# Value products of two attention steps in one TensorE block, and attention outputs packed to 16 partitions per head

## The chip, the cores and the metric

One core of a Trainium2 chip runs the whole program. The metric is the time of one execution on the device in microseconds, median of the runs. The core has five engines that work from one program, each through its own queue in order: PE (TensorE), DVE (VectorE), ACT (ScalarE), POOL (GpSimd) and SP, which here only issues DMAs. They are kept in step by semaphores that are written out by hand.

## The reference

A transformer block on 4 sequences of 2048 tokens, width 256, in fp32. First adaptive layer norm, then causal attention with 16 heads of 16 elements, an output projection, a gated residual, a second layer norm, and a mixture of 16 experts (4 per token) with one shared expert:

```
h = layernorm(x) * (1 + ca) + sa
scores = q @ k^T / 4, causal;  attn = softmax(scores);  out = attn @ v        (per head, 16 elements)
x = x + ga * (out.reshape(B, T, 256) @ out_w + out_b)
h = layernorm(x) * (1 + cb) + sb
x = x + gb * moe(h)
```

## The kernel before, in words

The work has three stretches. The first makes q, k and v and stores them to DRAM, q and k as three bf16 parts each (until about 347 us in the profile). The second is attention with the output projection and the routing beside it (347 to 2287 us). The third is the experts and the final sum (2287 to 3340 us).

**The plan.** `plan()` (L117) writes one list of items, `o.items`. Every engine's program walks the whole list and emits its own part of each item, so the list sets the order of work on all engines at once, and a semaphore wait ties one engine's part to another's. Items that are due later go into `late` with a count of steps (`tick`, L198).

**Attention.** It runs over 16 groups `g` (a sequence `g // 4` and four of its heads, `g % 4`), and in each over 40 steps `i`, `STEPS[i] = (c, kt)`: query chunk `c` of 512 tokens, key tile `kt` of 128. A chunk has 4, 8, 12 or 16 steps; its last four are diagonal, with 512, 384, 256 and 128 queries left. A step has these parts:

- `st` (L944, matmul L956), one per head `j`: scores, 98 rows by 128 keys by up to 512 queries, into PSUM banks 0 to 3. Heads 0 and 1 make half `p = 0`, heads 2 and 3 half `p = 1`. An `st` waits until the exponential of the same half of the step before has read its banks (L954).
- `exp` (L1499, L1506), one per half: ACT reads two banks, 1024 columns in a full step, and writes one of `NP` SBUF buffers `P` (4 KB per partition each). It waits until the value product of the buffer's last owner is done. On diagonal steps POOL cuts the buffer to the causal part (L1623).
- `pv` (L960, L975): the value product. Four fp32 matmuls, one per head, each with 17 columns of V as weights (16 and a column of ones for the denominator), write to partitions 32j to 32j+16 of PSUM bank 7. They address four different 32-column strips of the array; the trace shows each as two instructions, four side by side. `pv` runs two steps behind `st`: `pend` holds the steps that still wait for it.
- `max` (L927, matmuls L934 and for the causal mask L937; reduction L1338 on DVE): row maxima for the group after this one, 160 per group, through PSUM banks 4, 5 and 6 in turn. Each `max` waits until DVE has freed the bank of the third one before. `neg` and `nturn` (L943, L1342 to L1353, L1603) turn and store them.

The list of a step (L282 to L305), `one()` being the next `max` item of the four or so that a step has:

```
o("st", g, i, 0)
one()
o("st", g, i, 1)
o("exp", g, i, 0)
one()
if len(pend) == 2:
    values(*pend.pop(0))
one()
o("st", g, i, 2)
one()
o("st", g, i, 3)
o("exp", g, i, 1)
while done < want:
    one()
```

**The end of a chunk.** After a chunk's last `pv`, `oc` (L1507) copies bank 7 to one of two buffers `osb` on ACT. SP brings the denominators to 128 partitions (L758), DVE inverts them (L1372), SP stores them and loads them back spread over 32 partitions per head (L764, L769), and POOL multiplies (`on`, L1632), which writes `ON[:, gi, 512c:512c+512]`: 32 partitions for each head, 16 of them used, and four such tiles `gi` for 16 heads.

**Output projection.** `project(b)` (L206) goes over the 16 token tiles of a sequence in seven stages: `o_load`, `o_proj` (L978, matmul L987: four fp32 matmuls of 256 columns, one per `gi`, against `wo_s` of [128, 4, 256] with zero rows where `ON` has no data), `o_x1`, `o_stat`, `o_h2`, `o_turn` (L997), `o_logits` (L1008). It is pumped at two items per step in every group with `g % 4 == 3`, at four in the group after it; the last sequence is finished beside the experts. An `o_proj` is put in the list only after the `on` of the fourth group. Routing (`route`, many small DVE instructions) and the scatter (indirect DMAs on POOL) of the first half of the tokens run in groups 8 to 15.

Of the kernel before, what the change touches and what calls it, by code (L numbers as in the profile page):

```python
# [7 lines left out]
F32 = mybir.dt.float32  # L8
# [24 lines left out]
XT, PT_, NP, XI, XS, YG, RB, XQ = 3, 3, 5, 5, 6, 3, 8, 6  # L33
# [83 lines left out]
def plan():  # L117
# [153 lines left out]
    for g in range(16):  # L271
# [10 lines left out]
        for i in range(40):  # L282
# [13 lines left out]
            if len(pend) == 2:  # L296
# [86 lines left out]
def program(nc, x, wqk, wv, bqk, bv, wo, ob, gw, gbias, w13, w2, cT, wmod, ropec, ropes, consts, fconst, out):  # L383
# [14 lines left out]
    with ExitStack() as ctx:  # L398
# [10 lines left out]
        wo_s = A("wo_s", [128, 4, 256], F32)  # L409
# [12 lines left out]
        osb = A("osb", [128, 2, 512], F32)  # L422
# [21 lines left out]
        on_at = A.at  # L444
        ON = A("ON", [128, 4, T], F32)
# [6 lines left out]
        P = A("P", [128, NP, 2, 512], F32)  # L452
        assert A.at <= int(nc.sbuf_usable_end)
# [25 lines left out]
        bv_s = A_("bv_s", [128, 4], F32)  # L479
        bvB = A_("bvB", [128, 4, 128], F32)  # L480
# [35 lines left out]
        A.at = on_at  # L516
        acc = A("acc", [128, MT, 256], F32)
        assert A.at <= qo_at
# [140 lines left out]

        y_bank = {n: 6 if n < NI[0] or (n - NI[0]) % 2 == 0 else 7 for n in range(len(jobs))}  # L660
# [5 lines left out]
        def _(sync):  # L666
# [11 lines left out]
            for name, *at in o.items:  # L678
# [54 lines left out]
                elif name == "attend":  # L733
# [13 lines left out]
                    for k in (0, 1):  # L747
                        sync.dma_start(KO[96:98, k, :, :], KO[96:98, 2, :, :]).then_inc(s["l_ones"], 16)
                    sync.dma_start(gw_s[:, :, :], gw.rearrange("(k p) n -> p k n", p=128)).then_inc(s["l_rt"], 16)
                    sync.dma_start(fc_s[:, :], fconst).then_inc(s["l_rt"], 16)  # L750
                    sync.dma_start(gbB[:, :], gbias.partition_broadcast(128)).then_inc(s["l_rt"], 16)
                elif name == "oc":
# [5 lines left out]
                    sync.dma_start(d16[:, k, :], osb[16:113:32, k, :].rearrange("p (a f) -> p a f", f=16)).then_inc(s[f"l_d{k}"], 16)  # L758
                elif name == "inv":
# [8 lines left out]
                    for j in range(4):  # L768
                        sync.dma_start(rden[32 * j:32 * j + 32, k, :], rd_d[n, j].partition_broadcast(32)).then_inc(s[f"l_rd{k}"], 16)  # L769
                elif name == "o_load":  # L770
                    b, t = at
                    i = 16 * b + t
                    if t == 0:
# [3 lines left out]
                        sync.dma_start(gaB[:, :], mod_d[0, b].partition_broadcast(128)).then_inc(s["l_ga"], 16)  # L777
# [976 lines left out]
```

## Time and profile before

| | us |
|---|---|
| Runs shown | 3339.4, 3339.41, 3346.43 (median 3339.41) |
| The profiled execution, its own time | 3341.71 |
| Its span, first to last instruction | 3339.90 |
| PE busy | 3049.6 (91%) |
| DVE busy | 2285.6 (68%) |
| ACT busy | 1603.4 (48%) |
| POOL busy | 1317.3 (39%) |

PE is matmuls, PEld the loading of their weights, which runs beside them. A matmul's row lasts longer than the stretch between its start and the next one's start, since matmuls are pipelined: the starts tell what one costs. PEclk is the granted share of PE's clock, 1.00 being 2.4 GHz and 0.50 being 1.2 GHz. "PE busy" overstates what PE does by the tails of its pipeline.

### The profile page before, as it was taken

To read this page: it belongs to the slowest core of one execution; us is meant where nothing else is said; L and a number is where in the kernel's file an instruction comes from. 1 tells how busy PE (TensorE), PEld (TensorE's weight loads), DVE (VectorE), ACT (ScalarE), POOL (GpSimd) and SP (SyncE) were. 2 spreads that over 40 slices of the span, in tenths; PEclk is the share of its full clock that TensorE was granted. 3 is DMA by queue.
4 is the path that set the end of the run, shared out by engine and by line. 5 is a ranking of instruction groups with operands and counts; after the bars stand their busy time and mean duration, and the time that the engine had idled before them with its cause. 6 is when DMAs were issued, how large, how long until landed. Compare 5 with 4: busy or idle time off the path is not lost.

```text
span 3339.9 us, 50303 instructions
## 1 busy us (share of the span) xinstructions
PE 3049.6 (91%) x17106; PEld 1493.2 (45%) x17108; DVE 2285.6 (68%) x4981; ACT 1603.4 (48%) x2593; POOL 1317.3 (39%) x1684
## 2 busy tenths in 40 slices
PE   7777599999999999999999899997899999999998
PEld 4433133334433334333333433334666666666665
DVE  8788388887788887799987787822562223444487
ACT  3322456665466655465655466674333333333333
POOL 6756111224521124321126657633206644333275
PEclk9899799999999999899999999998999999999999
DMA  5832622222312232321223434234226655454486
GB/s 169 199 110 85 121 34 55 50 54 55 89 38 38 55 65 54 73 47 30 48 53 110 112 89 132 86 120 111 87 89 209 208 168 153 146 148 142 128 238 197
DMA packets 280103, 350.21 MB, mean 105 GB/s; under 512 B 58968, under 2 KB 236776, under 8 KB 279592
## 3 DMA queue, kind: packets, MB, share of 16 engines
q1 hardware_dynamic: 248972, 271.79, 31.4%
q0 software_dynamic: 30208, 71.87, 7.2%
q10 hardware_dynamic: 672, 3.34, 0.4%
q8 instruction: 141, 2.31, 0.3%
q14 instruction: 110, 0.90, 0.1%
HBM read 206.51 MB, written 139.21 MB: 104 GB/s over the span
## 4 chain that ended last, share of the span: by engine, by line
PE 68%; DVE 17%; POOL 4%; issue 4%; DMA 3%; ACT 2%; SPq 1%; POOLq 0%; DVEq 0%; ACTq 0%
PE PB L934 13%; PE PB L975 13%; PE PB L1037 12%; PE PB L956 10%; DVE mx L1338 10%; PE PB L1064 8%; PE PB L987 3%; PE PB L1050 2%; PE PB L1026 2%; POOL yg L1686 1%; PE PB L937 1%; PE PB L905 1%; DMA KO<-qk_parts 1%; DVE xn L1291 1%; DMA yg<-y_slots,sidu 1%
## 5 line engine op out<-in xcount | busy, mean ns | idle before, releaser
L1338 DVE TENSOR_REDUCE mx<-PB 128x1 f32<-128x512 f32 (+3 forms) x2560 | 1406.0, 602 | 253.1 <-PE PB L937 153.1
L1506 ACT ACTIVATE P<-PB 128x1024 f32<-128x1024 f32 (+3 forms) x1280 | 1101.0, 895 | 772.5 <-PE PB L956 769.2
L934 PE MATMUL PB<-KO,QO 96*128 96x512 bf16 (+3 forms) x2560 | 896.9, 356 | 87.4 <-DVE mx L1338 53.1
L956 PE MATMUL PB<-QO,KO 98*128 98x512 bf16 (+3 forms) x2560 | 820.0, 352 | 15.3 <-DVE PB L1363 11.6
L975 PE MATMUL PB<-P,V 128*17 128x512 f32 (+3 forms) x5120 | 601.5, 542 | 18.5 <-POOL P L1623 18.2
L934 PEld LDWEIGHTS PB<-KO,QO 96*128 96x128 bf16 x2560 | 250.2, 98 | 756.3 <-DVE mx L1338 505.2
L1037 PE MATMUL PB<-W,xT 128*128 (+1 forms) x1400 | 520.6, 495 | 19.9 <-issue 19.4
L1623 POOL TENSOR_SCALAR_AFFINE_SELECT P<-P 128x256 f32<-128x256 f32 x512 | 207.8, 415 | 559.7 <-ACT P L1506 555.2
L1430 DVE TENSOR_TENSOR ha<-sl,PB 128x192 f32<-128x192 f32 x350 | 123.7, 353 | 432.4 <-ACT sl L1551 431.9
L1064 PE MATMUL PB<-W,haT 96*128 (+1 forms) x1400 | 366.5, 384 | 16.5 <-DVE yo L1438 14.8
L1686 POOL DMA_INDIRECT yg<-y_slots,sidu x256 | 246.4, 963 | 340.9 <-DVE acc L1422 175.7
L956 PEld LDWEIGHTS PB<-QO,KO 98*128 98x128 bf16 x2560 | 242.8, 100 | 246.5 <-ACT P L1506 92.4
L1037 PEld LDWEIGHTS PB<-W,xT 128*128 128x128 f32 x1400 | 241.5, 193 | 124.1 <-issue 32.2
L1551 ACT ACTIVATE sl<-PB 128x192 f32<-128x192 f32 x350 | 115.9, 331 | 353.5 <-PE PB L1037 353.5
L1558 ACT ACTIVATE haT<-PB 96x256 f32<-96x256 f32 x350 | 133.0, 380 | 296.6 <-PE PB L1050 295.2
L1064 PEld LDWEIGHTS PB<-W,haT 96*128 96x128 f32 x1400 | 240.4, 191 | 41.6 <-issue 20.0
L937 PE MATMUL PB<-m,identb 128*128 128x128 bf16 x1024 | 228.9, 224 | 0.0
L1673 POOL DMA_INDIRECT x_slots<-Rsg,sidu x172 | 167.0, 971 | 70.1 <-issue 43.3
L1603 POOL DMA_DIRECT2D QO<-nh x128 | 66.7, 523 | 290.0 <-DVE nh L1353 288.1
L975 PEld LDWEIGHTS PB<-P,V 128*17 128x17 f32 x5120 | 85.7, 95 | 200.6 <-issue 163.3
L1438 DVE COPY yo<-PB 128x256 f32<-128x256 f32 x286 | 120.9, 423 | 62.0 <-PE PB L1064 53.6
L1026 PEld LDWEIGHTS PB<-ident,xq 128*128 128x128 f32 x700 | 99.4, 142 | 122.0 <-issue 65.7
(157 smaller groups left out, 2851.6 us busy)
## 6 DMA issues: line engine op xcount, KB each, us to landing
xq<-x_slots SPq DMA_DIRECT2D x286, 128.0 KB, 2.4
y_slots<-yo SPq DMA_DIRECT2D x286, 128.0 KB, 1.7
qk_parts<-pt SPq DMA_DIRECT2D x192, 128.0 KB, 2.4
KO<-qk_parts SPq DMA_DIRECT2D x96, 256.0 KB, 4.8
rden<-rden_rows SPq DMA_DIRECT2D x256, 64.0 KB
QO<-qk_parts SPq DMA_DIRECT2D x16, 768.0 KB, 7.9
v_rows<-vst SPq DMA_DIRECT2D x16, 544.0 KB, 3.4
V<-v_rows SPq DMA_DIRECT2D x16, 544.0 KB, 6.0
```

The source lines that it names most:

```text
L934: mm = pe.matmul(PB[:, bank, 0:n], QO[0:96, k3, j, 128 * t:128 * t + 128], KO[0:96, k3, j, 512 * kc:512 * kc + n], start=True, stop=True)
L937: mm = pe.matmul(PB[:, bank, n - 128:n], identb[:, :], m1[:, :], start=False, stop=True, skip_group_check=True)
L956: mm = pe.matmul(PB[:, j, 0:n], KO[0:98, k3, j, 128 * kt:128 * kt + 128], QO[0:98, k3, j, q0:q0 + n], start=True, stop=True)
L975: mm = pe.matmul(PB[32 * j:32 * j + 17, 7, c0:512], V[:, g % 2, kt, 17 * j:17 * j + 17], P[:, pbuf(g, i, j // 2), j % 2, 0:n], start=kt == ...
L1026: mm = pe.transpose(PB[:, k, 128 * f:128 * f + 128], xq[n % XQ][:, 128 * f:128 * f + 128], ident[:, :])
L1037: mm = pe.matmul(PB[:, 2 + k, 0:2 * I], xT[:, k, f, :], W13[f][:, expert(n), :], start=f == 0, stop=f == 1)
L1064: mm = pe.matmul(PB[:, bank, 0:256], haT[:, k, f, :], W2[f][:, expert(n), :], start=f == 0, stop=f == 1)
L1338: dve.tensor_reduce(mx[:, j, t, kc:kc + 1], PB[:, u.bank[item], 0:n], AX.X, ALU.max).then_inc(s["mx"], 1)
L1506: act.activation(P[:, pbuf(g, i, p), :, 0:n], PB[:, 2 * p:2 * p + 2, 0:n], ACT.Exp, scale=0.25).then_inc(s["exp"], 1)
L1623: pool.affine_select(out=P[:, k, :, 0:128], in_=P[:, k, :, 0:128], compare_op=ALU.is_ge, fill=0.0, base=0, pattern=[[0, 2], [1, 128]], cha ...
L1673: pool.indirect_dma_start(xg_d[p][:, :], bass.IndirectOffsetOnAxis(sidu[:, i, j:j + 1], 0), hs[k], None).then_inc(s[f"w_s{p}{k}"], 16)
L1686: pool.indirect_dma_start(yg[:, k, j, :], None, y_d[p][:, :], bass.IndirectOffsetOnAxis(sidu[:, i, j:j + 1], 0)).then_inc(s[f"l_yg{k}"], 16)
```

## The change

- A step pops value products only when three are pending, and then two of them, one behind the other. So a block of value products stands in every second step, with two steps' products in it, and `pv` runs two and three steps behind `st`.
- `NP`, the number of exponential buffers, goes from 5 to 9.
- `on` multiplies in place, in `osb`, which has three buffers now. A new item `pack`, one step later, copies the 16 used partitions of each head to their place in an `ON` of [128, 2, T] with four DMAs on SP, 32 KB each. `oc` waits for the pack of the chunk three before.
- `o_proj` has two matmuls for each token tile in place of four, with `wo_s` of [128, 2, 256]. It comes after the `pack` of the fourth group. The same holds for the one product of the value bias with `wo_s` at the start.
- Some loads share semaphores (`l_att`, `l_mods`), `ON` and `acc` lie elsewhere in SBUF.

```diff
-XT, PT_, NP, XI, XS, YG, RB, XQ = 3, 3, 5, 5, 6, 3, 8, 6
+XT, PT_, NP, XI, XS, YG, RB, XQ, OS = 3, 3, 9, 5, 6, 3, 8, 6, 3
...
-                    while stages[d] == "o_proj" and not o.has("on", b, 3, (it - d) // 4):
+                    while stages[d] == "o_proj" and not o.has("pack", b, 3, (it - d) // 4):
...
             late.append([10, [("on", g // 4, g % 4, c)]])
+            late.append([11, [("pack", g // 4, g % 4, c)]])
...
-            if len(pend) == 2:
+            if len(pend) == 3:
+                values(*pend.pop(0))
                 values(*pend.pop(0))
...
-        osb = A("osb", [128, 2, 512], F32)
+        osb = A("osb", [128, OS, 512], F32)
...
-        ON = A("ON", [128, 4, T], F32)
...
+        ON = A("ON", [128, 2, T], F32)
...
+        packed = {n: (s[f"w_on{n % OS}"], 64 * (n // OS + 1)) for n in range(64)}
...
+                elif name == "pack":
+                    b, gi, c = at
+                    n = 4 * (4 * b + gi) + c
+                    q.wait_ge(s["on"], n + 1)
+                    if b:
+                        q.wait_ge(s["proj"], o.n("o_proj", b - 1, 4 * c + 3))
+                    for j in range(4):
+                        row = 64 * (gi % 2) + 16 * j
+                        sync.dma_start(ON[row:row + 16, gi // 2, 512 * c:512 * c + 512],
+                                       osb[32 * j:32 * j + 16, n % OS, :]).then_inc(s[f"w_on{n % OS}"], 16)
...
-                    q.wait_ge(s["on"], o.n("on", b, 3, t // 4))
+                    for gi in range(4):
+                        q.wait_ge(*packed[4 * (4 * b + gi) + t // 4])
...
-                    for gi in range(4):
-                        mm = pe.matmul(PB[:, bank, 0:256], ON[:, gi, 128 * t:128 * t + 128], wo_s[:, gi, :], start=gi == 0, stop=gi == 3)
+                    for k in (0, 1):
+                        mm = pe.matmul(PB[:, bank, 0:256], ON[:, k, 128 * t:128 * t + 128], wo_s[:, k, :], start=k == 0, stop=k == 1)
...
-                    if n >= 2:
-                        q.wait_ge(s["on"], n - 1)
-                    act.activation(osb[:, n % 2], PB[:, 7, :], ACT.Copy).then_inc(s["oc"], 1)
+                    if n >= OS:
+                        q.wait_ge(*packed[n - OS])
+                    act.activation(osb[:, n % OS], PB[:, 7, :], ACT.Copy).then_inc(s["oc"], 1)
...
-                    if b:
-                        q.wait_ge(s["proj"], o.n("o_proj", b - 1, 4 * c + 3))
-                    pool.tensor_tensor(ON[:, gi, 512 * c:512 * c + 512], osb[:, n % 2], rden[:, n % 2], ALU.mult).then_inc(s["on"], 1)
+                    pool.tensor_tensor(osb[:, n % OS], osb[:, n % OS], rden[:, n % 2], ALU.mult).then_inc(s["on"], 1)
```

## Rows read from the trace of the kernel before

**Rows 1.** The page: the chain that ended last, by engine.

```profile
PE 68%; DVE 17%; POOL 4%; issue 4%; DMA 3%; ACT 2%; SPq 1%; POOLq 0%; DVEq 0%; ACTq 0%
```

**Rows 2.** Windows: groups 1, 3, 4, 9, 11, 15, then the experts; columns in the first line.

```profile
core 0: us, PE busy (x) PEld busy (x) DVE busy (x) ACT busy (x) POOL busy (x), PEclk, DMA share, GB/s
492.80:599.60 106.80, 104.32 (x710) 36.50 (x710) 90.56 (x176) 69.58 (x84) 22.30 (x46) 1.00 0.24 47
706.40:834.80 128.40, 125.07 (x814) 52.89 (x813) 101.50 (x217) 72.92 (x90) 45.13 (x78) 1.00 0.29 64
834.80:970.40 135.60, 128.96 (x830) 55.43 (x829) 106.07 (x232) 74.12 (x94) 52.63 (x91) 0.96 0.28 62
1455.80:1573.20 117.40, 108.12 (x710) 35.50 (x709) 110.17 (x229) 70.02 (x84) 23.77 (x44) 1.00 0.23 42
1690.50:1826.20 135.70, 127.50 (x814) 52.44 (x815) 110.45 (x252) 73.11 (x90) 58.92 (x92) 1.00 0.37 92
2191.60:2286.70 95.10, 90.66 (x602) 33.48 (x600) 12.20 (x45) 72.02 (x91) 41.64 (x73) 1.00 0.37 120
2286.70:3339.90 1053.20, 966.47 (x4333) 668.85 (x4322) 492.93 (x1307) 354.17 (x1065) 416.82 (x447) 0.98 0.53 159
```

**Rows 3.** Waits in group 1 (492.8 to 599.6 us): total us, times, longest us.

```profile
ACT P L1506 <- PE PB L956: 36.4, 40, 1.6
...
DVE mx L1338 <- PE PB L937: 8.3, 13, 2.5
```

**Rows 4.** Timeline of a full step of group 1: start us, us.

```profile
577.00 0.38 PE L934 MATMUL PB<-KO,QO 96*128 96x512 bf16 x1
...
577.31 1.05 PE L975 MATMUL PB<-P,V 128*17 128x512 f32 x8
...
578.29 0.23 PE L934 MATMUL PB<-KO,QO 96*128 96x128 bf16 x1
...
578.86 0.60 PE L956 MATMUL PB<-QO,KO 98*128 98x512 bf16 x2
579.01 1.94 SPq L769 DMA_DIRECT2D rden<-rden_rows  x4
579.27 1.94 ACT L1506 ACTIVATE P<-PB 128x1024 f32<-128x1024 f32 x2 [1.05 <-PE PB L956]
```

**Rows 5.** Timeline at the end of attention: the last two value products, then the experts' first microseconds.

```profile
2286.10 0.85 PE L975 MATMUL PB<-P,V 128*17 128x256 f32 x16
...
2303.61 1.71 SPq L769 DMA_DIRECT2D rden<-rden_rows  x4
2307.16 1.26 POOL L1632 TENSOR_TENSOR ON<-osb,rden 128x512 f32<-128x512 f32 x1 [20.76 <-DMA rden<-rden_rows]
...
2309.95 0.47 PE L997 MATMUL PB<-ident,h2t 128*128 128x128 f32 x1 [12.98 <-POOL h2t L1657]
```

**Rows 6.** Timeline of two steps in group 15, which has no maxima.

```profile
2233.30 1.05 PE L975 MATMUL PB<-P,V 128*17 128x512 f32 x8
...
2235.25 1.05 PE L975 MATMUL PB<-P,V 128*17 128x512 f32 x8
```

**Rows 7.** Timeline: one output projection; lines: all of them in group 3.

```profile
747.93 1.89 PE L987 MATMUL PB<-wo_s,ON 128*128 128x256 f32 x8
...
749.66 0.38 PE L956 MATMUL PB<-QO,KO 98*128 98x512 bf16 x1
...
L987 PE MATMUL PB<-wo_s,ON 128*128 128x256 f32 x72 | 17.5, 386 | 0.1
```

**Rows 8.** Windows before and in a stretch at the lower clock, in group 4.

```profile
901.60:905.00 3.40, 1.62 (x13) 0.49 (x5) 2.96 (x9) 1.62 (x3) 3.24 (x6) 1.00 0.11 39
905.00:911.80 6.80, 6.69 (x27) 2.90 (x27) 2.68 (x10) 1.55 (x3) 2.50 (x5) 0.50 0.27 77
```

**Rows 9.** Timeline: the projection that waits for the last chunk, group 12; a small DMA's landing.

```profile
1872.45 1.99 PE L987 MATMUL PB<-wo_s,ON 128*128 128x256 f32 x8 [2.61 <-POOL ON L1632]
...
QO<-nh POOLq DMA_DIRECT2D x128, 4.0 KB, 1.6
```

More of the change, by code:

```diff
@@ L408, in program @@
         obB = A("obB", [128, 256], F32)
-        wo_s = A("wo_s", [128, 4, 256], F32)
+        wo_s = A("wo_s", [128, 2, 256], F32)
         mx = A("mx", [128, 4, 16, 4], F32)
@@ L478, in program @@
         bqk_s = A_("bqk_s", [128, 4], F32)
-        bv_s = A_("bv_s", [128, 4], F32)
-        bvB = A_("bvB", [128, 4, 128], F32)
+        bv_s = A_("bv_s", [128, 2], F32)
+        bvB = A_("bvB", [128, 2, 128], F32)
         r = A_("r", [128, 2, 4, 512], F32)
@@ L747, in _ @@
                     for k in (0, 1):
[L748 to L751, printed above, removed]
+                        sync.dma_start(KO[96:98, k, :, :], KO[96:98, 2, :, :]).then_inc(s["l_att"], 16)
+                    sync.dma_start(gw_s[:, :, :], gw.rearrange("(k p) n -> p k n", p=128)).then_inc(s["l_att"], 16)
+                    sync.dma_start(fc_s[:, :], fconst).then_inc(s["l_att"], 16)
+                    sync.dma_start(gbB[:, :], gbias.partition_broadcast(128)).then_inc(s["l_att"], 16)
                 elif name == "oc":
@@ L894, in _ @@
                     q.wait_ge(s["c_m"], 2)
-                    for gi in range(4):
-                        mm = pe.matmul(PB[:, 7, 256:512], bvB[:, gi, :], wo_s[:, gi, :], start=gi == 0, stop=gi == 3)
+                    for k in (0, 1):
+                        mm = pe.matmul(PB[:, 7, 256:512], bvB[:, k, :], wo_s[:, k, :], start=k == 0, stop=k == 1)
                     mm.then_inc(s["m_bv"], 1)
@@ L952, in _ @@
                     if g:
-                        q.wait_ge(s["l_ones"], 32)
+                        q.wait_ge(s["l_att"], 80)
                     if o.n("exp", g, i, p) > 2:
@@ L985, in _ @@
                         q.wait_ge(*freed[item])
-                    for gi in range(4):
-                        mm = pe.matmul(PB[:, bank, 0:256], ON[:, gi, 128 * t:128 * t + 128], wo_s[:, gi, :], start=gi == 0, stop=gi == 3)
+                    for k in (0, 1):
+                        mm = pe.matmul(PB[:, bank, 0:256], ON[:, k, 128 * t:128 * t + 128], wo_s[:, k, :], start=k == 0, stop=k == 1)
                     mm.then_inc(s["proj"], 1)
@@ L1002, in _ @@
                     q.wait_ge(s["lT"], i + 1)
-                    q.wait_ge(s["l_rt"], 48)
+                    q.wait_ge(s["l_att"], 80)
                     if u.bank[item] == 7:
@@ L1141, in route @@
                 q.wait_ge(s["sge"], p + 1)
-                q.wait_ge(s["l_rt"], 48)
+                q.wait_ge(s["l_att"], 80)
                 ts(rk, sg, 1.0, None, ALU.add)
@@ L1636, in _ @@
                     q.wait_ge(s["xo"], i + 1)
-                    q.wait_ge(s["l_ga"], 16 * (b + 1))
+                    q.wait_ge(s["l_mods"], 32 * (b + 1))
                     pool.tensor_tensor(xo[:, i % 2], xo[:, i % 2], gaB[:, :], ALU.mult).then_inc(s["xg"], 1)
@@ L1718 @@
     cols = [(z * D + head + 2 * np.arange(8)[None, :] + o).reshape(-1) for z in (0, 1) for o in (0, 1)]
-    wo = np.zeros((4, 4, 32, D), np.float32)
-    wo[:, :, 0:HD, :] = np.asarray(L0_attn_out_w).reshape(4, 4, HD, D)
-    bv = np.zeros((4, 4, 32), np.float32)
-    bv[:, :, 0:HD] = qkv_b[2 * D:].reshape(4, 4, HD)
+    wo = np.asarray(L0_attn_out_w).reshape(2, 128, D)
+    bv = qkv_b[2 * D:].reshape(2, 128)
     w1 = np.concatenate([np.asarray(L0_ffn_w1), np.asarray(L0_ffn_ws1)[None]], 0)
@@ L1732 @@
         "bqk": a(np.stack([qkv_b[c] for c in cols], 1)),
-        "bv": a(bv.reshape(4, 128).T),
-        "wo": a(wo.reshape(4, 128, D).transpose(1, 0, 2)),
+        "bv": a(bv.T),
+        "wo": a(wo.transpose(1, 0, 2)),
         "ob": a(np.asarray(L0_attn_out_b)),
```

14 lines of the change are left out of this document (6 added, 8 removed).

## The prediction

> **What bounds the kernel now.** I read the chain of waits first: 68% of the chain that ended last is PE, 17% DVE [rows 1]. So PE work is worth its time only where PE is the limit, and the windows tell where that is [rows 2]. Groups 1, 2, 5 and 6 are alike, 106.8 us each: PE is busy for 104.3, DVE for 90.6, ACT for 69.6. Group 3 (and 7) carries nine tiles of output projection and is as full of PE: 125.1 of 128.4. Group 9 (and 10) carries routing, and there DVE is the limit, 110.2 of 117.4; in group 11 both are near it. Group 15 has no maxima: PE 90.7 of 95.1, DVE 12.2. The experts take 1053 us and the change touches only their first 70. The waits of group 1 say what has slack: ACT waits for scores 36.4 us, DVE for maxima about 8 at one line [rows 3].
>
> Then the timeline, for the price of a step [rows 4]. A bf16 matmul of 512 columns costs 0.22 us (two in 0.60, of which 0.38 is the tail). A block of value products starts at 577.31; the matmul before it started at 577.00 and was through at 577.22; the next one starts at 578.29. So a block takes 1.07 us. Its pure streaming I take from the projection, also fp32: eight instructions of 256 columns in 1.73 us, 0.216 each [rows 7], so 0.43 for 512 columns, and two such rounds are 0.86. **Each block thus pays 0.21 us around its work**, 0.09 before and 0.12 behind, for going to the four strips and back.
>
> **The change, part by part.**
>
> *Fewer blocks.* 640 blocks become 320; the last two stand together already, so 319 entries and exits go: 319 x 0.21 = 67 us of PE. Does a seam inside a block cost anything? Those last two steps (256 and 128 columns) take 0.85 us [rows 5]: 0.43 + 0.22 of streaming and the tail of 0.19 that the full block has (1.05 - 0.86). The seam is free, within 0.02. Each group has 20 pairs, 4.2 us to win.
>
> The Trainium skill, TensorEngine Tiling, section "Key Properties", says that changing the tiling mode drains TensorE; the row's 0.21 is that, and by this rule alone the 67 us would all arrive. The same page, section "PSUM Bottleneck", warns that tiling speeds up TensorE and not the emptying of PSUM, which speaks against the change.
>
> *What a block of two does to the exponentials.* This is my main step. Before, each step had one block between its second and third score, and ACT had even work. Now step A has 1.93 us of block and step B none. ACT starts 0.41 us after a half's second score begins (578.86 to 579.27), starts two in a row 0.92 apart, and one lasts 1.02 [rows 4]. Set t = 0 where PE leaves the block in A, with full widths and four maxima a step:
> - A: max 0, score 0.22, max 0.43, score 0.65. Its second exponential runs 1.06 to 2.08.
> - B: scores 0.86 and 1.30 with a max between. B's first exponential is ready at 1.71, but ACT is free at 1.98: 1.98 to 3.00. Two maxima, then B's third score wants 1.95 and must wait for A's second exponential, 2.08 and a little: about 0.15 lost. Max 2.32, fourth score 2.54.
> - Next A: its first score wants 2.75 and waits for B's first exponential, 3.00 and a little: about 0.27 lost.
>
> So such a pair saves 0.21 and loses 0.42. Real pairs have more PE work than I listed: 64 masks and 8 further items per group, mostly in these gaps, some 0.15 us per pair. Twelve pairs of a group are full, the others end sooner. For a group without a projection I take 0.2 us lost per pair against 0.21 won: the **gain is about 1 us of 4.2**, bounds +4.2 (nothing waits) and -4.2 (0.42 lost everywhere). DVE is no second brake there: three banks hold about 1.9 us of maxima, as long as the block.
>
> *Where the gaps are filled.* In groups 3 and 7 projection work follows most steps, 0.4 us on average, and covers the waits: 3.5 of 4.2 arrives. Groups 9 and 10: DVE limits, nothing.
>
> *Group 15.* No maxima fill the gaps. Before, a full step takes 1.95 us (2233.30 to 2235.25) [rows 6], a pair 3.90. By the same steps: scores 0, 0.22 (exponential 0.63 to 1.65), 0.44, 0.65 (1.55 to 2.57); the next score waits from 0.87 to 1.65, the one of the next step from 2.09 to 2.57; the block starts at 3.10 and ends at 4.94. Twelve pairs lose 1.0 each, the narrow ones little. But the nine projections there hide in these waits: they used to show in full, 9 x 1.73 = 16 us. I take -2 for the group, bounds -10 and +12.
>
> *Half the projection.* 64 tiles go from eight instructions to four: 64 x 4 x 0.216 = 55 us of PE [rows 7], 0.86 per tile. In groups 3 and 7: 9 x 0.86 = 7.7 each, all seen, since PE hardly waits. Groups 4, 8, 12: seven tiles, 6.0. Seven are beside the experts; the first of them lies before the 13 us stall at 2309.95 [rows 5] and gives nothing.
>
> *Packing.* 256 DMAs of 32 KB, 16 rows each. On SP four such issues take 1.94 us [rows 4], idle time of SP. It waits there for `on`; behind it are the loads of q and k for two groups on, the rows for the projection, and the stores that free their buffers. These have steps to spare. The landing of a small DMA is 1.6 us [rows 9], so a pack is done some 3.5 us after `on`. The list gives one step, about 3 us, in exchange. Only the projection of the last chunk is close: in group 12 it waited 2.6 us for `on` [rows 9]. I add 1 us in each of groups 4, 8 and 12. At the start of the experts pack sits on SP ahead of the loads of expert inputs; `on` ends at 2308.4, and PE is held until 2309.95 anyway by POOL's queue: 0 to +2, I take 0. POOL's multiply is the same; `oc` waits for the pack of three chunks back, which is due earlier than the `on` of two chunks back that it waited for.
>
> *Buffers.* Nine `P` buffers cover the longer lag: the second half of a step finds its buffer's last product done in the block just before it. The lag also helps the even steps where POOL's cuts come late behind the scatter (groups 13 to 15), 1.5 us each. The shared semaphores and the smaller first load: 0.
>
> *The sum*, in us: group 0 -2 (half of it waits for a load); groups 1, 2, 5, 6 -1 each; 3 and 7 -7.7 - 3.5 = -11 each; 11 -6, as DVE is at 110 of 135.7 [rows 2]; 4 -6 + 1 - 2 = -7; 8 -6; 12 -5; 9 and 10 0; 13 and 14 -1.5 each; 15 -2; experts -5. Together -62. It is made against the profiled execution (span 3339.9, own time 3341.7), which is 2.3 above the median of 3339.4; I put it to the median: **3277 us**.
>
> **The rivals.**
>
> *Everything arrives.* ACT's waits find enough to fill them. For it: ACT is busy only 65% in group 1. Against it: the wait is a latency, not a load, and the arithmetic above has no slack. 67 less 17 for groups 8 to 11, and 53 of the projection: -103, 3236 us.
>
> *Slower.* One mechanism: the exponential of step A's second half gates B, and B's first gates the next A, with nothing to fill it. The savings are 67 + 55 = 122, so from 0.38 us lost per pair on average the kernel is slower. If the full 0.42 holds in all 304 pairs outside group 15 and that group loses its 12 and more, it is 128 + 20 - 122 = +26: 3365 us. Against it: masks, extra maxima and projections do stand in the gaps.
>
> *The clock.* In group 4, 3.4 us in which PE was busy for 1.62 were followed by 6.8 at the granted clock of 0.50, that is 1.2 GHz, against 2.4 before [rows 8]. In group 15 the stretch without a block would have 1.7 us of scores in 3.1. If the clock fell behind each of its 12 full pairs, at 1.7 us lost each, with a few elsewhere, it costs 25: 3302 us. The Trainium skill, TensorE: Matmul & The Clock Gate, section "Why this matters for your kernels", says likewise that idle gaps between bursts of matmuls bring the slower clock back.
>
> *Packing on the path.* SP, held for `on`, delays stores and loads of the projection, and the first and the last projections of each sequence wait for the pack: 8 x 3.5 = 28 us, 3305 us. For it: POOL's queue already makes one wait in group 12. Against it: a step of distance was added.
>
> That the change does not do what it says is excluded for the projection (the count of matmuls) and nearly so for the seam.
>
> **How the numbers follow.** My forecast 0.50, everything arrives 0.17, clock 0.10, packing 0.14, slower 0.09. The forecast's own range, by its bounds, is 3248 to 3310. The whole range leaves out the slower case and the far edge of the fastest: 3230 to 3318. A measurement of this kernel can tell 0.2% from no change, 6.7 us. Faster 0.85, no change 0.07 (tails of the clock and packing cases), slower 0.08.
>
> **What would show it.** In the profile after: half the L975 blocks, each pair 1.93 us; projections of 0.87 us; score matmuls in group 1 that wait for the exponential at two places of a pair, 0.1 to 0.3 us each; group 1 at 105 to 107 us; group 3 near 117; group 9 unchanged; group 15 near 93. I am wrong if group 1 falls to 102.6 (no waits) or passes 109, if the clock of group 15 drops, or if the projections wait for DMAs.

## The result: 2% slower, and the profile after

| | before | after |
|---|---|---|
| median, us (runs) | 3338.27 (8) | 3404.39 (8) |
| lowest to highest | 3333.99 to 3346.43 | 3400.82 to 3412.6 |
| profiled execution: own time / span | 3341.71 / 3339.90 | 3408.31 / 3406.6 |

The ratio is 1.0200, interval 1.0187 to 1.0213. The prediction was 3277 with a range of 3230 to 3318, and gave "slower" 0.08.

The page of the kernel after: span, then the chain that ended last (before: PE 68%, DVE 17% [rows 1]).

```profile
span 3406.6 us, 49859 instructions
...
PE 60%; DVE 21%; POOL 5%; issue 4%; DMA 4%; ACT 3%; SPq 2%; DVEq 0%; POOLq 0%; ACTq 0%
```

The windows of the kernel after, for groups 1, 3, 4, 9, 11, 15 and the experts, with the columns of [rows 2].

```profile
496.10:608.00 111.90, 105.80 (x710) 37.55 (x710) 89.17 (x176) 70.35 (x84) 22.07 (x45) 1.00 0.25 49
720.00:850.20 130.20, 118.94 (x773) 47.63 (x772) 100.11 (x215) 73.56 (x90) 43.46 (x76) 0.99 0.30 67
850.20:991.80 141.60, 127.88 (x808) 53.02 (x807) 103.82 (x233) 75.33 (x94) 54.28 (x93) 0.94 0.28 64
1492.80:1620.00 127.20, 111.77 (x711) 37.27 (x711) 112.17 (x229) 70.90 (x84) 23.67 (x44) 0.97 0.22 43
1743.10:1882.80 139.70, 123.32 (x772) 48.72 (x771) 110.01 (x252) 73.60 (x90) 56.86 (x89) 0.96 0.36 91
2257.00:2364.60 107.60, 87.01 (x560) 29.77 (x558) 12.60 (x44) 70.30 (x90) 41.65 (x72) 0.94 0.35 110
2364.60:3406.60 1042.00, 957.44 (x4302) 661.09 (x4300) 493.07 (x1308) 354.21 (x1066) 415.72 (x447) 0.98 0.54 161
```

Against [rows 2], group 1 went from 106.8 to 111.9 although its value products take less PE time. Group 9, forecast unchanged, grew by 9.8 and group 15 by 12.2. (Group 15 ends here with its last value product, at 2286.95 us in the kernel before, which makes it 95.4 us long; [rows 2] cut it at 2286.7.) The experts shrank by 11. In all, attention gave away 79 us, the experts brought 10.9 and the prologue, which is all that comes before attention, 1.6; that is the 66.7 by which the spans differ.

The timeline of the kernel after, one pair of steps of group 1 (start us, us, engine, line):

```profile
583.87 0.38 PE L946 MATMUL PB<-KO,QO 96*128 96x512 bf16 x1
...
584.18 1.91 PE L987 MATMUL PB<-P,V 128*17 128x512 f32 x16
...
586.02 0.23 PE L946 MATMUL PB<-KO,QO 96*128 96x128 bf16 x1
...
586.35 4.45 DVE L1351 TENSOR_REDUCE mx<-PB 128x1 f32<-128x128 f32 x8 [0.69 <-PE PB L949]
...
587.00 3.88 ACT L1519 ACTIVATE P<-PB 128x1024 f32<-128x1024 f32 x4 [1.91 <-PE PB L968]
...
587.62 0.38 PE L946 MATMUL PB<-KO,QO 96*128 96x512 bf16 x1
588.07 0.10 PEld L968 LDWEIGHTS PB<-QO,KO 98*128 98x128 bf16 x1 [0.41 <-ACT P L1519]
588.08 0.39 PE L968 MATMUL PB<-QO,KO 98*128 98x512 bf16 x1
...
588.52 0.86 PE L968 MATMUL PB<-QO,KO 98*128 98x512 bf16 x2
588.99 0.10 PEld L968 LDWEIGHTS PB<-QO,KO 98*128 98x128 bf16 x1 [0.58 <-ACT P L1519]
...
589.97 1.91 PE L987 MATMUL PB<-P,V 128*17 128x512 f32 x16
...
592.24 0.69 DVE L1351 TENSOR_REDUCE mx<-PB 128x1 f32<-128x512 f32 x1 [1.45 <-PE PB L946]
```

Three things are to be seen. The matmul ahead of the block is through at 583.87 + 0.22 = 584.09 and the next one starts at 586.02: the block of two takes 1.93 us, where two single ones, measured in the same way, take 2 x 1.07 = 2.14 [rows 4]. The saving is there, and there is no seam. ACT runs four exponentials back to back (587.00 to 590.88), and PE's scores wait for it at the two places that the prediction names: the one at 588.08 could have started at 587.84 (a 512-column matmul takes 0.22), and of the two that begin at 588.52 the second waits for 588.99 or later, where 588.74 was possible. The third thing the prediction had ruled out: **DVE runs dry during the block**. It ends at 586.35 + 4.45 = 590.80, 0.83 us into the block, and gets nothing until 592.24.

The groups of PE instructions in groups 1 to 14 of the kernel after (496.1 to 2257.0): busy us, mean ns, idle us just before them.

```profile
L946 PE MATMUL PB<-KO,QO 96*128 96x512 bf16 (+2 forms) x2240 | 773.8, 356 | 54.2 <-DVE mx L1351 44.0
L968 PE MATMUL PB<-QO,KO 98*128 98x512 bf16 (+3 forms) x2242 | 731.5, 352 | 17.1 <-ACT P L1519 11.5
```

The same two groups in the kernel before (492.8 to 2191.6):

```profile
L934 PE MATMUL PB<-KO,QO 96*128 96x512 bf16 (+2 forms) x2240 | 785.5, 354 | 24.1 <-DVE mx L1338 19.7
L956 PE MATMUL PB<-QO,KO 98*128 98x512 bf16 (+3 forms) x2242 | 725.4, 350 | 0.4 <-ACT P L1506 0.4
```

The first line is the scores for maxima, which wait for DVE, the second the scores for exponentials, which wait for ACT. These idle times understate the loss: the tail of a matmul in front of a gap counts as busy (0.38 us recorded, 0.22 when followed at once), so a gap of 0.24 shows as some 0.08.

Now the other half of the change. The timeline of the kernel after, in group 3, where a projection needs the chunk that was packed just before:

```profile
789.52 1.27 POOL L1643 TENSOR_TENSOR osb<-osb,rden 128x512 f32<-128x512 f32 x1
...
794.17 0.72 POOL L1668 TENSOR_TENSOR h2t<-h2t,modB 128x256 f32<-128x256 f32 x1
...
794.92 0.32 SPq L804 DMA_DIRECT2D h_rows<-h2t  x1
...
795.28 2.41 SPq L780 DMA_DIRECT2D ON<-osb  x4
...
800.75 1.76 PE L1000 MATMUL PB<-wo_s,ON 128*128 128x256 f32 x4 [3.48 <-DMA ON<-osb]
```

`on` ends at 790.79, but SP comes to the pack only 4.5 us later. What stands ahead of it in SP's queue is the store of `h2t`, a step of the projection of other tiles, and POOL makes that `h2t` until 794.89. Then SP issues for 2.4 us, and PE starts 3.1 us after the last issue. The windows of the kernel after around it show what PE and its clock do:

```profile
793.90:797.30 3.40, 3.30 (x27) 1.12 (x27) 3.33 (x9) 2.67 (x4) 1.72 (x4) 1.00 0.19 55
797.30:800.70 3.40, 0.00 (x0) 0.00 (x0) 1.10 (x2) 1.02 (x1) 1.15 (x2) 1.00 0.27 70
801.10:804.50 3.40, 3.40 (x11) 1.73 (x10) 1.20 (x3) 0.78 (x1) 0.00 (x0) 0.50 0.46 109
```

PE stands for some 3.4 us and then works at the granted clock of 0.50, 1.2 GHz. The Trainium skill, TensorE: Matmul & The Clock Gate, section "Why this matters for your kernels", says that idle gaps between bursts of matmuls bring the slow clock back, and the trace agrees: 1.00 before the gap, 0.50 behind it. PE waits for a pack seven times in the run, 26.5 us in all.

### The profile page after: what moved, and what is told of

It is laid out like the page before. It is cut to its first block, busy times and chain, and to the rows that moved or that the text cites. A ratio compares the mean times of both kernels' runs of the same rounds, so it can differ in the third digit from the quotient of the medians.

```text
span 3406.6 us, 49859 instructions
## 1 busy us (share of the span) xinstructions
PE 3026.5 (89%) x16846; PEld 1468.3 (43%) x16848; DVE 2268.8 (67%) x4981; ACT 1612.4 (47%) x2593; POOL 1313.1 (39%) x1684
## 4 chain that ended last, share of the span: by engine, by line
PE 60%; DVE 21%; POOL 5%; issue 4%; DMA 4%; ACT 3%; SPq 2%; DVEq 0%; POOLq 0%; ACTq 0%
DVE mx L1351 14%; PE PB L987 14%; PE PB L1050 11%; PE PB L946 10%; PE PB L968 8%; PE PB L1077 7%; POOL yg L1697 3%; ACT P L1519 2%; PE PB L1063 2%; PE PB L1039 2%; PE PB L1000 2%; PE PB L917 1%; DMA KO<-qk_parts 1%; PE PB L949 1%; DVE xn L1304 1%
## 5 line engine op out<-in xcount | busy, mean ns | idle before, releaser
L1351 DVE TENSOR_REDUCE mx<-PB 128x1 f32<-128x512 f32 (+3 forms) x2560 | 1389.4, 600 | 333.5 <-PE PB L949 202.0
L946 PE MATMUL PB<-KO,QO 96*128 96x512 bf16 (+3 forms) x2560 | 884.6, 357 | 118.2 <-DVE mx L1351 80.3
L987 PE MATMUL PB<-P,V 128*17 128x512 f32 (+3 forms) x5120 | 549.3, 547 | 7.4 <-POOL P L1636 7.0
L987 PEld LDWEIGHTS PB<-P,V 128*17 128x17 f32 x5120 | 119.2, 98 | 278.6 <-issue 235.6
```

The lines of the kernel that those rows point to most:

```text
L946: mm = pe.matmul(PB[:, bank, 0:n], QO[0:96, k3, j, 128 * t:128 * t + 128], KO[0:96, k3, j, 512 * kc:512 * kc + n], start=True, stop=True)
L987: mm = pe.matmul(PB[32 * j:32 * j + 17, 7, c0:512], V[:, g % 2, kt, 17 * j:17 * j + 17], P[:, pbuf(g, i, j // 2), j % 2, 0:n], start=kt == ...
L1351: dve.tensor_reduce(mx[:, j, t, kc:kc + 1], PB[:, u.bank[item], 0:n], AX.X, ALU.max).then_inc(s["mx"], 1)
```

## The experiments

Theory A: the loss is made by the block of two; engines that empty PSUM are starved and then late. Rival B: the packing makes it, by waits for its DMAs and the clock behind them. Within A there are two rivals for the engine that is late: ACT (the prediction's main step) or DVE.

**One part at a time.** Packing alone, the kernel after with

```diff
-            if len(pend) == 3:
-                values(*pend.pop(0))
+            if len(pend) == 2:
                 values(*pend.pop(0))
```

> The changed kernel with one value product in every step again (two pending, one popped), everything else as changed. Burst theory (the block of two starves the exponentials and maxima behind it, and that is the loss): group 1 returns to 106.8 us, group 15 to under 93, and the whole is faster than before, by 55 us of projection less some 25 to 40 us that the waits for the pack cost: 3295 to 3325 us. Rival, packing is the loss: still slower than before, over 3345 us.

And the block of two alone: the kernel before with

```diff
-XT, PT_, NP, XI, XS, YG, RB, XQ = 3, 3, 5, 5, 6, 3, 8, 6
+XT, PT_, NP, XI, XS, YG, RB, XQ = 3, 3, 9, 5, 6, 3, 8, 6
...
-            if len(pend) == 2:
+            if len(pend) == 3:
+                values(*pend.pop(0))
                 values(*pend.pop(0))
...
-        ON = A("ON", [128, 4, T], F32)
...
+        ON = A("ON", [128, 2, T], F32)
...
-                        mm = pe.matmul(PB[:, bank, 0:256], ON[:, gi, 128 * t:128 * t + 128], wo_s[:, gi, :], start=gi == 0, stop=gi == 3)
+                        mm = pe.matmul(PB[:, bank, 0:256], ON[:, gi // 2, 128 * t:128 * t + 128], wo_s[:, gi, :], start=gi == 0, stop=gi == 3)
...
-                    pool.tensor_tensor(ON[:, gi, 512 * c:512 * c + 512], osb[:, n % 2], rden[:, n % 2], ALU.mult).then_inc(s["on"], 1)
+                    pool.tensor_tensor(ON[:, gi // 2, 512 * c:512 * c + 512], osb[:, n % 2], rden[:, n % 2], ALU.mult).then_inc(s["on"], 1)
...
```

Nine buffers only fit beside a smaller `ON`, so two groups of four heads share one tile of it and the output of one of the two is overwritten; the amount of work is that of the kernel before. (`ON` and `acc` also change places in SBUF.)

> The kernel before with only the block of two, nine exponential buffers; the projection has four matmuls as before and nothing is packed. To make room ON has two of its four tiles, so half of the attention outputs are overwritten by the other half; the instructions are the same in count and size. Burst theory: group 1 at 112 us, group 15 over 105, the whole at 3338 plus about 85 to 100 us: 3420 to 3440. Rival, packing is the loss: near 3338 or faster by up to 60 us.

Measured: packing alone 3327.93 (3322.04 to 3333.9, 5 runs), ratio 0.9957 (0.9938 to 0.9976). The block alone 3432.91 (3430.68 to 3436.92, 4 runs), ratio 1.0275 (1.0254 to 1.0297). The expectations held for group 1 and for the block alone as a whole. They missed in three places: packing alone was to come to 3295 to 3325, its group 15 to under 93 (it took 101.5), and group 15 of the block alone to over 105 (it took 101.8, at a clock of 1.00). Windows of packing alone, groups 1 and 15:

```profile
487.70:594.50 106.80, 104.31 (x710) 36.47 (x709) 90.61 (x176) 69.57 (x84) 22.22 (x46) 1.00 0.27 52
2184.10:2285.60 101.50, 86.64 (x560) 27.28 (x558) 12.15 (x44) 71.64 (x90) 41.43 (x72) 0.93 0.37 117
```

Group 1 of the block alone:

```profile
499.70:611.60 111.90, 105.80 (x710) 37.54 (x709) 89.23 (x176) 70.37 (x84) 22.02 (x45) 1.00 0.24 45
```

So the loss in group 1 is the block's, all of it: 106.8 without, 111.9 with, whatever the projection does. A stands, and B cannot explain the slowdown. But packing alone brings 15 us where its arithmetic is 55, and its group 15 is longer than before (101.5 against 95.4, at a clock of 0.93). So B is where the projection's gain went; the run with a later projection, below, tests that.

**Which engine.** Halve the work of one of the two engines that empty PSUM, in the kernel after and, as a control, in the kernel before. Half the exponentials: POOL sets `P` to 1.0 once before attention, and only the first half of the columns of each tile is exponentiated, so half of the exponentials are left out.

```diff
-                    act.activation(P[:, pbuf(g, i, p), :, 0:n], PB[:, 2 * p:2 * p + 2, 0:n], ACT.Exp, scale=0.25).then_inc(s["exp"], 1)
+                    q.wait_ge(s["pz"], 1)
+                    act.activation(P[:, pbuf(g, i, p), :, 0:n // 2], PB[:, 2 * p:2 * p + 2, 0:n // 2], ACT.Exp, scale=0.25).then_inc(s["exp"], 1)
...
+                    q.wait_ge(s["xn"], 16)
+                    q.wait_ge(s["qk"], 64)
+                    pool.memset(P[:, :, :, :], 1.0).then_inc(s["pz"], 1)
```

> The changed kernel with the exponential of only the first half of each step's queries (the other half of P keeps a constant), so ACT needs about 0.5 in place of 0.93 us for each. If the wait of scores for exponentials makes the loss (my timeline), group 1 falls from 111.9 to about 103 to 104 us. If the loss is the wait of maxima matmuls for DVE, group 1 stays over 109. If both, it lands between, near 107.

> Control: the kernel before with the same half exponentials. All theories: group 1 unchanged at 106.8 us within 1, since ACT ends no wait there that matters. A larger fall would say that ACT was a limit before too.

Half the maxima: each maximum is taken over the first half of its tile's columns.

```diff
-                    dve.tensor_reduce(mx[:, j, t, kc:kc + 1], PB[:, u.bank[item], 0:n], AX.X, ALU.max).then_inc(s["mx"], 1)
+                    dve.tensor_reduce(mx[:, j, t, kc:kc + 1], PB[:, u.bank[item], 0:n // 2], AX.X, ALU.max).then_inc(s["mx"], 1)
```

> The changed kernel with the reductions of the maxima over only the first half of their columns, so DVE needs about 0.3 in place of 0.56 us each. If the wait of scores for exponentials makes the loss, group 1 stays over 110 us. If the maxima's three banks do, it falls to 103 to 106.

> Control: the kernel before with the same half reductions. Group 1 falls by the waits for DVE that it has, 2 to 5 us, to 102 to 105.

Then both edits in the kernel after:

> The changed kernel with half exponentials and half reductions together. DVE-and-ACT theory (the block of two saves its 4.2 us per group, and all that is lost is waits for the two engines that empty PSUM, DVE first, ACT behind it): group 1 at 99 to 101 us, 4 below the kernel before with half reductions (103.8). Rival, the block itself costs something beyond the waits: group 1 stays at 103 or more.

These five kernels ran once each, in us: the kernel before 3339.99 with half the exponentials and 3223.06 with half the maxima; the kernel after 3394.01, 3232.29 and, with both, 3185.64. The kernel before, unchanged, took 3345.19 beside the first four and 3340.55 (median of 9) beside the last.

The table has, from the profiled executions, the spans of group 1 and of groups 1 to 14; the idle time of PE before its two lines of scores in groups 1 to 14 (`mx` the scores for maxima, `exp` those for exponentials); and, for group 1 alone, how long PE stands before the same scores, counted from the starts in the trace: what passes between two starts beyond what the first matmul takes when the next one follows at once. This count has no tails in it. `mx` has in it the few turns of finished maxima (`nturn`), which wait for DVE too.

| | group 1 | groups 1 to 14 | idle mx | idle exp | group 1: stands mx | stands exp |
|---|---|---|---|---|---|---|
| before | 106.8 | 1698.8 | 24.1 | 0.4 | 4.1 | 0.4 |
| before, half exponentials | 106.7 | 1703.9 | 25.4 | 0.0 | 4.1 | 0.3 |
| before, half maxima | 103.8 | 1611.4 | 2.3 | 0.0 | 1.2 | 0.5 |
| after | 111.9 | 1760.9 | 54.2 | 17.1 | 11.3 | 3.5 |
| after, half exponentials | 111.2 | 1749.1 | 59.1 | 4.9 | 12.3 | 1.0 |
| after, half maxima | 104.6 | 1628.1 | 11.3 | 25.2 | 1.8 | 5.9 |
| after, both halves | 100.4 | 1585.1 | 12.4 | 4.9 | 2.3 | 0.8 |

The lines behind three rows of the idle columns, one kernel each. After with half the exponentials, 497.0 to 2246.1:

```profile
L946 PE MATMUL PB<-KO,QO 96*128 96x512 bf16 (+2 forms) x2240 | 772.6, 355 | 59.1 <-DVE mx L1351 46.9 <-DVE xo L1392 0.8
L968 PE MATMUL PB<-QO,KO 98*128 98x512 bf16 (+3 forms) x2243 | 724.7, 351 | 4.9 <-ACT P L1520 4.5
```

After with half the maxima, 453.8 to 2081.9:

```profile
L946 PE MATMUL PB<-KO,QO 96*128 96x512 bf16 (+2 forms) x2240 | 744.2, 352 | 11.3 <-DVE mx L1351 11.0
L968 PE MATMUL PB<-QO,KO 98*128 98x512 bf16 (+3 forms) x2243 | 739.6, 352 | 25.2 <-ACT P L1519 12.7 <-issue 0.2
```

After with both, 455.4 to 2040.5:

```profile
L946 PE MATMUL PB<-KO,QO 96*128 96x512 bf16 (+2 forms) x2240 | 744.1, 352 | 12.4 <-DVE mx L1351 11.4
L968 PE MATMUL PB<-QO,KO 98*128 98x512 bf16 (+3 forms) x2242 | 722.5, 351 | 4.9 <-ACT P L1520 4.5
```

Relief of ACT alone takes the waits for exponentials away and gives them to DVE: group 1 gains 0.7 of 5.1. Relief of DVE alone brings group 1 to 0.8 above its control (104.6 against 103.8), and the idle time for ACT rises from 17 to 25. With both relieved, group 1 is at 100.4, 3.4 **below** the control with half the maxima. The kernel before with both halves was not run, but in that control PE no longer waits for exponentials at all (idle 0.0), and half the exponentials alone change a control by 0.1, so it serves. Here most of the saving of 4.2 arrives.

So the saving is real, and two engines take it back. The rows say in what parts. In group 1 of the kernel after, PE stands 7.2 us longer than before for DVE and 3.1 us longer for ACT (the count is good to about 1 us: the two add up to 10.3, and 9.3 are lost). With DVE as the only brake (half the exponentials) the group is 4.5 above its control, with ACT as the only brake 0.8, with neither 3.4 below, with both 5.1 above: one brake alone takes back 7.9 or 4.2, both together 8.5. DVE comes first, and ACT stands right behind it. The Trainium skill, TensorEngine Tiling, section "PSUM Bottleneck", says that tiling speeds up TensorE and not the emptying of PSUM; the trace agrees in that the emptying took the saving back. Its advice to use both ScalarE and VectorE for it is no cure here: both are used, and PE waits for both.

**Another place for the block.** The kernel after with the two pops behind the step's last scores and further items:

```diff
-            if len(pend) == 3:
-                values(*pend.pop(0))
-                values(*pend.pop(0))
...
+            if len(pend) == 3:
+                values(*pend.pop(0))
+                values(*pend.pop(0))
             pend.append((g, i))
```

> The changed kernel with the block of two put at the end of its step, behind the fourth score and its exponential, so that both exponentials of a step run beside it. If DVE's three banks are the loss, moving the block changes little: group 1 within 2 us of 111.9, group 15 (no maxima) falls from 107.6 to under 102. If the exponentials were the loss in group 1, it falls there by 3 to 4 us.

One execution: 3481.33, group 1 116.5 and group 15 107.4. Both parts of the expectation were wrong. The timeline of this kernel in group 1:

```profile
600.58 4.81 DVE L1351 TENSOR_REDUCE mx<-PB 128x1 f32<-128x512 f32 x9 [1.07 <-PE PB L946]
...
604.24 1.91 PE L987 MATMUL PB<-P,V 128*17 128x512 f32 x16
...
606.72 0.69 DVE L1351 TENSOR_REDUCE mx<-PB 128x1 f32<-128x512 f32 x1 [1.34 <-PE PB L946]
```

DVE's dry stretch is about as long (1.34 us), and PE stands longer for DVE: its idle time before scores for maxima is 90.3 us in groups 1 to 14, against 54.2, and in group 1 the count from the starts is 16.0, against 11.3; for exponentials it stays (3.4 and 3.5). So the further loss is DVE's again. Why this place is worse is argued only: the block no longer parts the scores for maxima inside a step, so more of them meet the three banks at once. A block in the middle of a step was the better of these two places.

**A later projection.** Packing alone, with the projection held until four steps behind the pack in the list:

```diff
-                    while stages[d] == "o_proj" and not o.has("pack", b, 3, (it - d) // 4):
+                    while stages[d] == "o_proj" and not o.has("packed", b, 3, (it - d) // 4):
...
             late.append([11, [("pack", g // 4, g % 4, c)]])
+            late.append([15, [("packed", g // 4, g % 4, c)]])
```

> Packing alone (single value products in every step), and the projection of a chunk is put in the list four steps later than the pack, not in the next step. Wait theory (packing alone gives only 15 us of 55 since the first projection of a chunk waits for the pack's DMAs, 34 us in seven places, and the clock falls after these): the waits vanish and the whole falls from 3328 to 3285 to 3300 us, group 4 from 138 to under 132, group 15 from 101.5 to under 95. Rival, the projection never was on the path: it stays within 8 us of 3328.

3293.17 (3282.14 to 3303.13, 5 runs), ratio 0.9858 (0.9837 to 0.9879): 35 us less than packing alone, as expected, and group 15 with its 85.6 too; group 4, expected under 132, took 134.4, at a clock of 0.94. PE no longer waits for a pack anywhere; in packing alone there were eight such waits, 34 us, among them this one (timeline of packing alone, group 4):

```profile
870.09 2.47 SPq L779 DMA_DIRECT2D ON<-osb  x4
...
874.69 2.07 PE L999 MATMUL PB<-wo_s,ON 128*128 128x256 f32 x4 [5.80 <-DMA ON<-osb]
```

Groups 1, 3 and 15 of the kernel with the later projection:

```profile
491.60:598.40 106.80, 104.32 (x710) 36.47 (x710) 90.61 (x176) 69.57 (x84) 22.23 (x46) 1.00 0.27 52
705.20:822.10 116.90, 114.83 (x763) 44.38 (x762) 99.53 (x209) 72.02 (x89) 39.27 (x71) 1.00 0.34 71
2165.30:2250.90 85.60, 81.18 (x550) 24.36 (x550) 11.25 (x38) 71.01 (x89) 37.55 (x67) 1.00 0.42 132
```

**The block again, on this better base**, and the longer lag without a block of two: two pops or one where `len(pend) == 3`.

> The change with the projection listed four steps later than the pack. The two costs are separate by my theory: against the kernel with packing, late projection and single blocks (3293 us) the block of two costs what it did before, 70 to 85 us, so 3365 to 3380; against the change (3404) the later projection gains 25 to 40. Rival, the cost of the block of two came partly from the waits for the pack: under 3350 us. Group 15, with no maxima: still 8 or more over the 85.6 us of single blocks, by the exponentials alone.

> Packing, late projection, single value products in every step, but three pending before one is popped, so each runs three steps behind its scores (nine buffers). The waits of value products for POOL's causal cuts in groups 11 to 14 (about 15 us there, one of 7) should go: 3280 to 3288 us, groups 12 to 14 lower by 2 to 5 each, group 1 unchanged at 106.8. If the distance were itself what hurt the block of two, group 1 would rise to over 108.

With the block of two 3369.72 (3366.52 to 3375.66, 4 runs), ratio 1.0092 (1.0076 to 1.0108). With the lag alone 3281.18 (3278.08 to 3284.68, 5 runs), ratio 0.983 (0.9816 to 0.9843), the best version. Groups 1 and 15 of the kernel with the block of two on this base:

```profile
499.40:611.70 112.30, 106.19 (x711) 37.76 (x710) 89.23 (x176) 70.36 (x84) 21.85 (x44) 1.00 0.25 49
2229.60:2323.70 94.10, 79.50 (x550) 26.37 (x548) 10.83 (x38) 69.50 (x89) 37.47 (x66) 1.00 0.38 120
```

All three parts of the expectation for the block of two held, and the time expected for the lag did too.

In group 15 there are no maxima, no pack waits and the clock is at 1.00 in both kernels; the 94.1 - 85.6 = 8.5 us are the wait for exponentials, alone. PE's scores there, without the block of two and with it:

```profile
L968 PE MATMUL PB<-QO,KO 98*128 98x512 bf16 (+3 forms) x162 | 41.3, 349 | 2.8 <-ACT P L1519 1.8
```

```profile
L969 PE MATMUL PB<-QO,KO 98*128 98x512 bf16 (+3 forms) x162 | 40.9, 349 | 14.4 <-ACT P L1520 13.1 <-POOL P L1637 0.7
```

Over groups 1 to 14 the spans are 1673.7 and 1730.2 us. There PE's idle times before its scores, without the block of two:

```profile
L946 PE MATMUL PB<-KO,QO 96*128 96x512 bf16 (+2 forms) x2240 | 790.1, 355 | 22.8 <-DVE mx L1351 17.9
L968 PE MATMUL PB<-QO,KO 98*128 98x512 bf16 (+3 forms) x2241 | 727.9, 352 | 0.0
```

And with it:

```profile
L947 PE MATMUL PB<-KO,QO 96*128 96x512 bf16 (+2 forms) x2240 | 773.3, 355 | 55.3 <-DVE mx L1352 42.0 <-DVE L L1422 1.2 <-DVE xo L1393 1.1
L969 PE MATMUL PB<-QO,KO 98*128 98x512 bf16 (+3 forms) x2243 | 732.8, 353 | 16.7 <-ACT P L1520 10.7 <-issue 0.2
```

The kernels differ in nothing but the blocks (the one without also lags by one step less). The last kernel, with the lag alone, shows that this distance is not what hurts: its group 1 takes 105.9. Against that kernel the block of two costs 3369.72 - 3281.18 = 88.5 us.

The lag alone gains 12 us by the medians, and the two intervals just overlap (0.9837 and 0.9843); the profiled executions are 23 apart, since one is among the slowest of its kernel and the other the fastest of its own. What it gains is in the main waits for POOL's cuts: the idle time of value products and of their weight loads for them, of the later projection, then of the lag.

```profile
  POOL P L1636: 70.9, 79
```

```profile
  POOL P L1636: 19.3, 38
```

For the value products alone it falls from 27.7 to 4.9 us in attention. Groups 13 and 14 fall from 109.6 and 112.0 to 105.9 and 106.8. Group 1 was expected to stay at 106.8 and fell by 0.9; that stays open.

All spans of the profiled executions, us:

| group | before | after | packing alone | + later projection | + block of two | + lag instead |
|---|---|---|---|---|---|---|
| 0 | 145.7 | 150.6 | 144.0 | 145.8 | 153.3 | 146.3 |
| 1 | 106.8 | 111.9 | 106.8 | 106.8 | 112.3 | 105.9 |
| 3 | 128.4 | 130.2 | 126.6 | 116.9 | 122.8 | 116.3 |
| 4 | 135.6 | 141.6 | 138.1 | 134.4 | 137.7 | 129.3 |
| 7 | 128.5 | 127.1 | 123.5 | 116.9 | 122.7 | 116.2 |
| 9 | 117.4 | 127.2 | 121.8 | 119.8 | 128.5 | 118.7 |
| 10 | 117.3 | 123.1 | 117.2 | 116.0 | 121.5 | 116.3 |
| 11 | 135.7 | 139.7 | 132.2 | 135.1 | 140.4 | 129.2 |
| 15 | 95.4 | 107.6 | 101.5 | 85.6 | 94.1 | 85.1 |
| experts | 1052.9 | 1042.0 | 1041.0 | 1048.8 | 1047.2 | 1058.3 |

## Why the prediction was wrong, step by step

*What bounds the kernel: right in the rows, wrong in the reading.* PE is busy 104.3 of 106.8, but DVE has only 16 us of slack in a group, and the block turned some of it into forced idle time. By [rows 2] DVE works 90.6 / 20 = 4.5 us per pair of steps, and the pair before lasts 5.34. After, it works 89.2 / 20 = 4.46 and sits idle 1.14 per pair, 0.3 more than before; together that is the 5.6 that the pair now lasts.

*Entries and exits: right.* 1.93 us per block of two, as forecast, instead of 2.14, and the run with both halves shows most of it arriving. By the Trainium skill, TensorEngine Tiling, section "Key Properties", a change of mode drains TensorE: the trace agrees in that a visit costs 0.21 us around its work. That this price is saved says nothing of whether it arrives at the end.

*"DVE is no second brake there: three banks hold about 1.9 us of maxima, as long as the block": **the step that failed.*** It put DVE's part of the loss at nothing, and DVE's part was the larger one. The claim would need three full banks when the block begins. But DVE keeps up with PE: it ran dry 0.83 us into the block, so it held less than one and a half tiles of work at 0.60 each. The stock in front of a block is what was produced last, and not what the buffers could hold. In group 1 PE stands 7.2 us longer for DVE, 0.36 per pair, where the sum has 0. With half the maxima, group 1's excess over its control falls from 5.1 to 0.8; the relief of ACT, on which the prediction spent its arithmetic, gives 0.7.

*"I take 0.2 us lost per pair": too low as the whole loss, about right for ACT.* Group 1 is 5.1 us longer with 4.2 less to do, so 9.3 us are lost in 20 pairs, 0.47 each. The two waits of the hand timeline happen as written (0.24 and some 0.26 us in the pair shown, where it says 0.15 and 0.27), but the pair shown is a full one. Over the whole group PE stands 3.1 us longer for ACT, 0.16 per pair, and 0.27 with DVE out of the way. So the discount from 0.42 to 0.2, made without a row, came out near for the engine that it was made for. What it left out was the other engine.

*Groups 3 and 7, "projection work covers the waits": failed for the block, right for the projection.* The block costs 5.9 and 5.8 there (122.8 and 122.7 against 116.9), as in group 1; it was to win 3.5. The halved projection brings 11.5 and 11.6 (128.4 to 116.9) as soon as nothing waits for its data, some of it because tiles move to later groups (763 matmuls in that window, 773 in the kernel after). By the change as made they moved by +1.8 and -1.4, where -11 each was forecast.

*Groups 9 and 10, "DVE limits, nothing": failed.* They grew by 9.8 and 5.8. Not all of the 9.8 is the block's: packing alone has group 9 at 121.8, at a clock of 0.97, so against that kernel the block adds 5.4 and 5.9, as much as elsewhere. That a dry stretch of DVE adds to a group that DVE bounds is argued from its mechanism; no run parts it from the clock, which is 0.97 and 0.99 in these groups of the kernel after.

*Group 15: the wait was sized right, what fills it in part.* With the block on the later projection, a full pair without a projection tile takes 5.02 us from the start of one block to the start of the next, where the hand timeline says 4.94. A full pair with a tile takes 5.40, so of a tile that costs 0.87 more than half hides in the waits, but not all. The net cost of the block is 8.5 us. In the change as made the group came to +12.2, beyond the bound of +12: packing alone took it from 95.4 to 101.5, with two waits for packs and a clock of 0.93.

*Packing, "+1 us in each of groups 4, 8 and 12": failed in size.* The prediction read a landing of 1.6 us and a done time 3.5 us after `on`. Measured, PE started 10.0 us after `on` in the case shown: 4.5 in which SP was held by the store ahead of the pack, 2.4 of issues, 3.1 until PE starts. The eight waits of 34 us in packing alone (seven of 26.5 in the kernel after) and the slow clock behind them took some 35 of the gain; the rival "packing on the path" (8 x 3.5 = 28 us) had the mechanism and nearly the number. One step in the list was taken as a step in time for all queues.

*Experts -5:* they brought 10.9. *The lag:* 1.5 us each were forecast for groups 13 and 14. Without the block of two it brings 3.7 and 5.2; under the block the two groups grew by 2.9 and 2.8.

*The rivals.* "Slower" happened, beyond its point of decision: 0.38 per pair, measured 0.47. Its mechanism was only part of it: it knows one brake, the exponentials, at 0.42 per pair, and they are the smaller part. Its 3365 us is near the 3369.72 of the kernel that has the block and no waits for packs, which is partly luck: a wait counted too high stands in for the one left out. The other 35 us to 3404 are what the later projection takes away. Its chance of 0.09 was too low, since its hand timeline was the only arithmetic on the table and had been discounted without a row for the discount. "The clock" is not a cause of the block's loss in groups 1 and 15: they run at 1.00 with the block once the packs are out of the way. In group 9 it may have a part (0.95 with the block, 0.99 without, on the later projection); that stays open. Of the warning signs, "group 1 passes 109", "the clock of group 15 drops" (0.94) and "the projections wait for DMAs" all came true.

*The sum.* The block of two costs 2.4 to 2.8% by the ratios to the kernel before, whichever kernel carries it: 3327.93 to 3404.39 with packing, 3293.17 to 3369.72 with the later projection, 3342.68 to 3432.91 alone (90 us). The first two are 76 and 77 us, or 81 and 78 if each time is taken against the kernel before that ran beside it. The packing brings 15 as made: 81 - 15 = +66. By the spans the forecast of -62 and the measured +66.7 are 129 apart: 26 in groups 1, 2, 5 and 6, 22 in groups 3 and 7, 16 in groups 9 and 10, 14 in group 15, and the rest in the other groups and the experts. Why the block costs some 10 us more when alone stays open; the projection is then twice as long, and nothing was run on that.

## What to carry to other kernels

Grouping short blocks on one engine saves their entries and exits, and starves every engine that this one feeds for twice as long. Before doing it, ask of each such engine how much work it holds when the block begins (its backlog, not its buffers) and how much slack it has over a period. If the backlog is shorter than the block, that engine idles, and where it has little slack it is late afterwards and the first engine waits for it. Put a data movement into a hand-written order at a distance that includes its queue's wait, its issues and its landing, and test "which engine waits" by halving each one's work with a control, since relief of one hands the wait to the other.

## What the runs showed beyond expectation

- A DMA of 16 rows within the chip's memory, 32 KB: 0.59 us of issue on SP (median of 256; in [rows 4] four loads take 1.94, 0.49 each), and in the wait shown of packing alone PE starts 2.1 us after the last issue ends (872.56 to 874.69), against a landing of 1.6 in [rows 9].
- Moving one block of 1.9 us from the middle to the end of a step cost 73 us more (3481.33 against 3408.31, one execution each), with not one instruction added.
- Halving a tile's columns for an engine of 85% load (DVE in group 1, 90.6 to 63.3 us of work) shortened the kernel before by 122 us (one execution each), which names the engine to work on: with a PE busy for 104 of 107 us, DVE's load still set 3 us of each plain group, and 12 of groups 9 and 10.
